# Second normalisation of a two-block kernel spread into the attention batches before it and the coupling net behind it

## The chip, the cores and the metric

The kernel runs on one core of one Trainium2 chip. The metric is the device time of one execution in microseconds (us). A core has TensorE (PE: matrix products, with PEld for its weight loads), VectorE (DVE), ScalarE (ACT), GpSimd (POOL) and SyncE (SP, which issues DMAs here), each with its own instruction stream; they meet on semaphores only.

## What is computed

Sixteen sequences of 256 tokens with 128 features go through two blocks. `_layernorm` has no weights.

```python
x = L0_attn_x                                   # (16, 256, 128), float32
xn = _layernorm(x, axis=-1)
s = _L0_attn_ref(xn, ...)                       # 16 heads of 8, window of 32 keys
g = _silu(_L0_ffn_ref(xn, ...))                 # 8 experts, top 1, capacity 641
x = x + s * g
xn = _layernorm(x, axis=-1)
s = _L1_attn_ref(xn, ...)                       # 16 heads of 8, causal
g = _silu(_L1_ffn_ref(xn, ...))                 # coupling net, below
x = x + s * g

# _L1_ffn_ref: the mean over the tokens of a sequence feeds a small net once,
# then three cycles of
tf = _coupling_net(out, ...)                    # 128 -> 128 -> 64 -> 32 -> 1
combined = 0.7 * gf + 0.3 * tf                  # gf: the net of the mean
coupling = BASE_COUPLING + adaptive_range * (combined - 0.5) * 2.0
out = out + coupling * _twist(out)
```

## The kernel before

Tokens lie in 32 tiles of 128 (`X[:, t, :]`, all in on-chip memory). A **chunk** is 4 tiles, or 2 sequences; there are 8 chunks. A **batch** n is one sequence; there are 16. The program runs in stages, and each engine's stream is written out stage by stage:

1. First normalisation. Per chunk: `statistics` (VectorE, L1176), `inverse_root` (POOL, L491: variance plus epsilon, then power -0.5), `normalise` (VectorE, L1186, into the staging buffer `XNS`), `turn_rows` (TensorE, L619: four transposes into PSUM bank pair `PS[0]`), `keep_columns` (ScalarE, L947: the turned columns into a staging buffer `XTS` and into `XNT`, and the rows from `XNS` into `XN`), `gate_logits` (TensorE, L628). VectorE then works out the routing (L1219 to L1259), and POOL scatters the 32 tiles' rows to their experts' slots in device memory.
2. Window attention of batches 0 to 7, `windowed(0, HALF)`.
3. Eight experts.
4. Window attention of batches 8 to 15, `windowed(HALF, B)`. Meanwhile POOL fetches the expert outputs with 32 indirect DMAs (`fetch`, L515), all eight chunks first, and then per chunk weighs them (L525) and multiplies them with the attention output `SRES` (L530, once that is kept).
5. Second normalisation, per chunk: `Tanh` of the weighed rows (ScalarE, L1129), gate (VectorE, L1420), addition to `X` (POOL, L534), then as in stage 1, with `keep_columns` also summing each sequence's columns into `CTX` (L956).
6. The mean's small net (L900, L934, L938 on TensorE), and the coupling net, whose steps `net_steps` (L187) puts into an order that every engine follows. Chunks are held as two groups p (0: chunks 0, 1, 4, 5; 1: chunks 2, 3, 6, 7), each with two sets (A, B); `load` copies a chunk of `XNT` into the state `U`, `first` to `fourth` are the net's four layers, k counts 3 cycles of 2 sets, 0 to 5. SP swaps the halves of each state by DMA (L464).
7. Causal attention of all 16 batches, with the output.

In `windowed`, a step n does, on VectorE: `largest(n, 0)` (L1286), `divide` parts 2 and 3 of batch n-2 around `turn(n-1, 1)` (L1301), `shift(n, 0)` (L1293), `largest(n, 1)`, `divide` part 0 of batch n-1 (L1268), `shift(n, 1)`, `divide` part 1, `turn(n, 0)`. TensorE does the two halves of the scores (L689, L701), the next batch's qk (L658) and v (L678), `project(n-2)` (L666) and `values(n-1)` (L713, L721). The last step also finishes batches n-1 and n. ScalarE does the exponentials (L1002, L1004), copies qk (L981, L984) and v (L995), and `keep` (L1009) counts `out_taken`. The steps are driven by `each` (L162), with a hardware loop over the middle batches. ScalarE's first `Exp` behind the experts' `Gelu` needs another function table, which is loaded where that instruction stands.

Of the kernel before, what the change touches and what calls it, by code (L numbers as in the profile page):

```python
# [27 lines left out]
P = 128  # L28
# [157 lines left out]

def net_steps():  # L187

    starts = "0load0A 0load1A 1load0A 1load1A 0load0B 0load1B 1load0B 1load1B 0first0 0first1 1first0 0second 1first1 0third 0fourth0 0fourth1"  # L190
# [3 lines left out]
    end = SETS * CYCLES  # L194
    for k in range(end + 1):
        for word in (starts if k == 0 else ends if k == end else goes).split():
# [24 lines left out]
def two_blocks(nc, d, out):  # L221
    ds = bass.ds
    with ExitStack() as ctx:
# [56 lines left out]
        ST = sb("ST", [P, 2, CT, 6])  # L280
        MV = sb("MV", [P, 2, CT, 2])
        VE = sb("VE", [P, 2, CT])
        RS = sb("RS", [P, 2, CT])
# [51 lines left out]
        def spread_values(copy, psV, par, heads, blocks, *func):  # L335

            for hh in heads:
# [22 lines left out]
        norm = [{s: sem(f"n{i}_{s}") for s in ("summed", "stats", "shifted", "scale", "rows", "turned", "cols") + own}  # L361
                for i, own in enumerate((("staged", "kept", "logits", "logits_kept"),
                                         ("weighted", "product", "tanh", "gated", "added")))]
# [15 lines left out]
        HALF = B // 2  # L379

# [101 lines left out]
        def _(pool):  # L482
# [8 lines left out]
            def inverse_root(i, c):  # L491

                m, par = norm[i], c % 2
                pool.wait_ge(m["stats"], c + 1)
                pool.tensor_scalar(VE[:, par, :], MV[:, par, :, 1], EPS, None, ALU.add).then_inc(m["shifted"], 1)
                pool.wait_ge(m["shifted"], c + 1)
                after(pool, m["rows"], c - 1)
                pool.tensor_tensor(RS[:, par, :], VE[:, par, :], powc[:, :], ALU.pow).then_inc(m["scale"], 1)

# [6 lines left out]
            pool.wait_ge(norm[0]["kept"], CHUNKS)  # L506
# [13 lines left out]
            for c in range(CHUNKS):  # L520
                fetch(c)
            for c in range(CHUNKS):
# [3 lines left out]
                                   ).then_inc(norm[1]["weighted"], 1)  # L526
                pool.wait_ge(norm[1]["weighted"], c + 1)
                pool.wait_ge(L0.out_taken, 2 * c + 2)
                Sc = SRES[:, CT * c:CT * c + CT, :]
                pool.tensor_tensor(Sc, Sc, Gc, ALU.mult).then_inc(norm[1]["product"], 1)  # L530
            for c in range(CHUNKS):
                m, par = norm[1], c % 2
                pool.wait_ge(m["gated"], c + 1)
                pool.tensor_tensor(X[:, CT * c:CT * c + CT, :], X[:, CT * c:CT * c + CT, :], SG[:, par, :, :], ALU.add  # L534
                                   ).then_inc(m["added"], 1)
                if c:
                    inverse_root(1, c - 1)
# [979 lines left out]
```

## Time and profile before

| | |
|---|---|
| Time, median of 3 runs | 632.77 us (631.28 to 635.39) |
| Profiled execution | 633.12 us, span 631.3 us |
| TensorE busy (PE) | 506.7 us, 80% |
| VectorE busy | 440.2 us, 70% |
| ScalarE busy | 410.5 us, 65% |
| POOL busy | 245.4 us, 39% |
| Mean granted TensorE clock | 0.92 |
| Second window attention | about 212 to 295 us |
| Second normalisation | about 295 to 324 us |
| Coupling net | about 324 to 399 us |
| Causal attention | about 399 to 631 us |

### The profile page before, as it was taken

What the parts mean: (1) busy time and instruction counts of PE and PEld (TensorE: products, weight loads), DVE (VectorE), ACT (ScalarE), POOL (GpSimd) and SP (SyncE); (2) the same over time, 40 slices, a digit from 0 to 9 for tenths busy, and PEclk for the clock granted to TensorE, in tenths of its full rate; (3) what the DMA queues carried; (4) which work ended last, traced back from release to release, by engine and by line L of the source; (5) the groups of instructions that cost most, each with busy time, mean ns of one, the idle gap of its engine ahead of it and who ended that gap; (6) DMA issues with size and microseconds to landing.
All of it is one profiled execution on the core that took longest, in us unless ns stands there. A gap on an engine that the chain in (4) does not pass through costs nothing.

```text
span 631.3 us, 19827 instructions
## 1 busy us (share of the span) xinstructions
PE 506.7 (80%) x8000; PEld 347.3 (55%) x8000; DVE 440.2 (70%) x854; ACT 410.5 (65%) x1170; POOL 245.4 (39%) x258
## 2 busy tenths in 40 slices
PE   3969875888889778862378999679999999899872
PEld 3957664676777666652232223446665666556641
DVE  6688996121121279975957988498999999999980
ACT  3678993334224599953356778497888878888860
POOL 4337710000000177842820000353666666756623
PEclk9989997899999979976558999599999999999987
DMA  9511120034223122000034540000000000000000
GB/s 258 159 52 54 57 90 3 0 99 132 78 77 100 31 54 57 22 2 1 1 80 96 124 91 10 1 3 2 11 11 10 8 17 8 8 8 15 13 10 25
DMA packets 27419, 29.63 MB, mean 47 GB/s; under 512 B 4833, under 2 KB 19170, under 8 KB 27362
## 3 DMA queue, kind: packets, MB, share of 16 engines
q1 hardware_dynamic: 25314, 24.64, 14.7%
q0 software_dynamic: 2048, 4.20, 2.4%
q8 instruction: 40, 0.66, 0.5%
q14 instruction: 17, 0.14, 0.1%
HBM read 12.84 MB, written 9.70 MB: 36 GB/s over the span
## 4 chain that ended last, share of the span: by engine, by line
PE 54%; DVE 24%; issue 11%; ACT 7%; POOL 2%; DMA 1%; DVEq 0%; POOLq 0%; ACTq 0%
PE ps L815 11%; PE ps L884 7%; PE ps L792 6%; DVE BIG L1346 4%; DVE MX L1335 4%; PE ps L908 4%; PE ps L876 4%; PE ps L713 3%; ACT BIG L1115 3%; DVE BIG L1301 3%; PE ps L721 2%; PE ps L666 2%; DVE MX L1286 2%; PE ps L918 2%; PE ps L922 2%
## 5 line engine op out<-in xcount | busy, mean ns | idle before, releaser
L1057 ACT ACTIVATE PRS<-ps,MX 128x32 f32<-128x32 f32 (+5 forms) x384 | 103.5, 433 | 16.2 <-DVE MX L1335 16.2
L1335 DVE TENSOR_REDUCE MX<-ps 128x4 f32<-128x512 f32 (+7 forms) x128 | 92.0, 738 | 22.6 <-PE ps L798 22.5
L792 PE MATMUL ps<-kz,qy 64*128 64x384 f32 (+7 forms) x512 | 86.0, 449 | 5.6 <-ACT PRS L1057 2.7
L517 POOL DMA_INDIRECT BIG<-y_rows,SLOT x32 | 30.3, 947 | 145.4 <-DMA y_rows<-GATES 135.9
L1115 ACT ACTIVATE BIG<-ps,b 128x336 f32<-128x336 f32 x64 | 32.8, 541 | 56.1 <-PE ps L876 54.3
L815 PE MATMUL ps<-BIG,Vbd 128*32 128x256 f32 (+7 forms) x1024 | 55.3, 294 | 16.3 <-DVE BIG L1346 16.3
L1398 DVE TENSOR_TENSOR GATES<-ps,b 112x384 f32<-112x384 f32 x16 | 8.9, 558 | 82.7 <-PE ps L884 82.7
L1346 DVE STREAM_TRANSPOSE BIG<-PRS 128x512 f32<-128x512 f32 (+2 forms) x96 | 61.2, 664 | 0.2 <-ACT PRS L1057 0.2
L1057 ACT ACTIVATE XNS<-ps,MX 128x256 f32<-128x256 f32 (+1 forms) x128 | 47.9, 526 | 15.7 <-DVE MX L1335 15.7
L792 PEld LDWEIGHTS ps<-kz,qy 64*128 64x128 f32 x512 | 41.6, 190 | 23.0 <-issue 16.7
L550 POOL TENSOR_TENSOR kz<-qkT,cf 128x512 f32<-128x512 f32 x16 | 16.6, 1040 | 95.9 <-ACT qkT L1046 95.9
L815 PE MATMUL ps<-BIG,cf 128*32 128x256 f32 (+7 forms) x1024 | 52.2, 289 | 0.0
L884 PE MATMUL ps<-BIG 128*112 128x128 f32 x384 | 43.9, 274 | 6.1 <-ACT BIG L1115 6.1
L884 PEld LDWEIGHTS ps<-BIG 128*112 128x112 f32 x384 | 42.3, 177 | 10.3 <-issue 5.3
L815 PEld LDWEIGHTS ps<-BIG,Vbd 128*32 128x32 f32 x1024 | 26.9, 110 | 37.2 <-issue 17.3
L1286 DVE TENSOR_REDUCE MX<-ps 128x16 f32<-128x1024 f32 x32 | 38.5, 1203 | 9.5 <-PE ps L701 9.4
L876 PE MATMUL ps<-BIG 128*128 128x336 f32 x128 | 39.4, 461 | 4.0 <-DVE BIG L1393 2.3
L625 PE MATMUL ps<-cf,XNS 128*128 128x128 f32 x64 | 17.7, 432 | 30.4 <-DVE XNS L1193 30.4
L508 POOL DMA_INDIRECT xin_rows<-XN,SLOT x32 | 31.4, 981 | 25.6 <-DVE SLOT L1257 16.2
L1002 ACT ACTIVATE PRS<-ps,MX 128x32 f32<-128x32 f32 (+1 forms) x128 | 28.1, 305 | 19.5 <-DVE PRS L1293 19.1
L561 POOL TENSOR_TENSOR Vbd<-GATES,cf 128x1024 f32<-128x1024 f32 x16 | 34.1, 2130 | 12.1 <-ACT GATES L1065 12.1
L701 PE MATMUL ps<-kz,qy 64*128 64x128 f32 (+1 forms) x512 | 36.7, 287 | 1.5 <-ACT qy L984 1.4
(160 smaller groups left out, 1155.8 us busy)
## 6 DMA issues: line engine op xcount, KB each, us to landing
BIG<-BIG SPq DMA_DIRECT2D x48, 128.0 KB, 2.3
BIG<-in_L_ffn_W_dram SPq DMA_DIRECT2D x16, 256.0 KB, 3.7
xin_rows<-zeros SPq DMA_DIRECT2D x1, 2688.0 KB
BIG<-xin_rows SPq DMA_DIRECT2D x8, 336.0 KB, 5.1
y_rows<-GATES SPq DMA_DIRECT2D x8, 336.0 KB, 2.9
X<-in_L_attn_x_dram SPq DMA_DIRECT2D x4, 512.0 KB, 7.5
out_dram<-OB SPq DMA_DIRECT2D x16, 128.0 KB, 1.8
b<-in_L_ffn_b_dram SPq DMA_DIRECT2D x1, 512.0 KB, 4.6
```

The lines of the kernel that those rows point to most:

```text
L508: pool.indirect_dma_start(xin_rows, bass.IndirectOffsetOnAxis(SLOT[:, t:t + 1], 0), XN[:, t, :], None, bounds_check=TRASH - 1, oob_is_err= ...
L561: pool.tensor_tensor(Vbd[:, par, :, :].rearrange("p k (g h d) -> p (k g) h d", h=HG, d=HD), VS[:, par, :].rearrange("p (k d) -> p k d", d= ...
L701: last = pe.matmul(both, q, kz[r:r + 64, par, :, k0:k0 + kn], start=False, stop=True, skip_group_check=True, tile_position=(r, 0))
L792: pe.matmul(both, q, kz[r:r + 64, par, :, 0:kn], start=(at == 0), stop=False, skip_group_check=True, tile_position=(r, 0))
L815: last = pe.matmul(psO[32 * g:32 * g + 32, part * S + q0:part * S + S], w, PT1[:, par, g, kb, q0:S], start=first and part == 0, stop=True, ...
L876: pe.matmul(PS[1 + (k % 4) // 2][:, k % 2, 0:C2], W1s[:, par, P * f:P * f + P], EBT[:, par, C2 * h:C2 * h + C2], start=True, stop=True).th ...
L884: t = pe.matmul(PS[3][0:ER, h, D * i:D * i + D], HT[:, f, at:at + ER], W2s[:, par, f, :], start=(f == 0), stop=(f == FC - 1))
L1057: last = act.activation(PR1[slot][:, to:to + kn], PS[slot][:, i, src:src + kn], ACT.Exp, bias=MX1[:, slot, j, i, g:g + 1])
L1115: act.activation(HT[:, f, C2 * h:C2 * h + C2], PS[1 + (k % 4) // 2][:, k % 2, 0:C2], ACT.Gelu, bias=b1[:, ds(FC * e + f, 1)]).then_inc(moe ...
L1286: dve.tensor_reduce(MX[:, u, :], PS[u][:, :, :].rearrange("p g (j k) -> p (g j) k", k=64), AX.X, ALU.max, negate=True).then_inc(A.largest_ ...
L1335: a = dve.tensor_reduce(MX1[:, slot, j, :, :], PS[slot][:, :, at:at + 2 * kn].rearrange("p i (g k) -> p i g k", g=2), AX.X, ALU.max, negat ...
L1346: a = dve.transpose(PT1[:, par, :, 0:j + 1, 32 * j:32 * j + 32], PR1[slot][:, 2 * at:2 * at + 4 * kn].rearrange("p (g k q) -> p g k q", g= ...
```

## The change

It does five things.

- The second normalisation of chunks 0 to 5 moves into the steps of batches 10 to 15 of the window attention. On VectorE, behind `turn(n, 0)`, a step of batch n has `normalise` of chunk n-12, `gate` of chunk n-10 and `statistics` of chunk n-11, as far as these exist; the last step also has `statistics(5)` and `normalise(4)` ahead of the last batch's division. ScalarE has one `tanh_of` a step, TensorE turns chunks 0 to 4 in the last step, ahead of and behind the last values, and ScalarE keeps their columns there. The steps of this second attention are written out, without a hardware loop (`unrolled`).
- Chunk 5 is turned behind the net's second matmul, and the normalisation of chunks 6 and 7 stands in the net's first cycle (turned in k = 0 and k = 1); their `load` moves to k = 1. The mean's net is run in two parts, sequences 0 to 11 and 12 to 15.
- POOL's queue is interleaved: fetches of later chunks, weigh, product, add and root of earlier ones, in an order written out by hand. There is one set of statistics buffers per chunk. The tanh, the gated rows and the normalised rows of the second normalisation all go through `XN` instead of staging buffers.
- The first normalisation writes straight to `XN`, the turns wait for half chunks, and ScalarE makes one copy per chunk (columns to `XNT`), from which the gate logits are also computed. The six casts of constants come behind the first `normalise`.
- The exponential of `ebias` (and with it the table load) moves ahead of the second attention, and the net's small constants on VectorE too.

```diff
+def unrolled(begin, end, step):
+    for n in range(begin, end):
+        step(n, (n - begin) % 2, min(n - begin, 2), min(end - 1 - n, 2))
...
-    starts = "0load0A 0load1A 1load0A 1load1A 0load0B 0load1B 1load0B 1load1B 0first0 0first1 1first0 0second 1first1 0third 0fourth0 0fourth1"
+    starts = "0load0A 0load1A 1load0A 1load1A 0load0B 0load1B 0first0 0first1 1first0 0second 1first1 0third 0fourth0 0fourth1"
...
+    late = goes.replace("0second", "0second 1load0B 1load1B")
...
+        TURN_AT = ((0, 0), (0, 1), (1, 0), (1, 1), (0, 0), (0, 1), (1, 1), (1, 1))
+        MEAN_PARTS = (slice(0, 12), slice(12, 16))
...  GpSimd
-            for c in range(CHUNKS):
-                fetch(c)
...
+            fetch(0)
+            fetch(1)
+            for c in (0, 1, 2):
+                fetch(c + 2)
+                weigh(c)
+                product(c)
+            add_gated(0)
+            fetch(5)
+            weigh(3)
+            product(3)
+            add_gated(1)
+            inverse_root(1, 0)
+            fetch(6)
+            weigh(4)
+            product(4)
+            add_gated(2)
+            inverse_root(1, 1)
+            fetch(7)
+            weigh(5)
+            add_gated(3)
+            inverse_root(1, 2)
+            product(5)
+            weigh(6)
+            add_gated(4)
+            inverse_root(1, 3)
+            weigh(7)
+            product(6)
+            add_gated(5)
+            inverse_root(1, 4)
+            inverse_root(1, 5)
+            add_gated(6)
+            inverse_root(1, 6)
+            product(7)
+            add_gated(7)
+            inverse_root(1, 7)
...  TensorE, windowed step
+                    if not left and begin:
+                        pe.wait_ge(A.probs_made, A.U * n + 1)
+                        turn_new(0)
+                        turn_new(1)
                     if not left:
                         project(A, w_out0, n - 1, 1 - par)
                         values(n, par)
+                    if not left and begin:
+                        turn_new(2)
+                        turn_new(3)
+                        pe.wait_ge(norm[1]["cols"], 1)
+                        turn_new(4)
+                    if not left:
                         project(A, w_out0, n, par)
...  TensorE, net
+                if (step, p, k, s) == ("first", 0, 0, 1):
+                    pe.wait_ge(norm[1]["cols"], 2)
+                    turn_new(5)
...
+                if (step, p, k, s) == ("fourth", 0, 0, 1):
+                    pe.wait_ge(norm[1]["cols"], 4)
+                    turn_new(6)
+                if (step, p, k) == ("second", 0, 1):
+                    pe.wait_ge(ffn[1]["g3"], 1)
+                    turn_new(7)
...  ScalarE, windowed step
                     probs(n, par, 1)
+                    if begin and n >= HALF + 1:
+                        tanh_of(n - HALF - 1)
+                    if not left and begin:
+                        keep_new(0)
+                        keep_new(1)
                     if not left:
                         keep(n - 1, 1 - par)
+                    if not left and begin:
+                        tanh_of(7)
+                        keep_new(2)
+                        keep_new(3)
+                        keep_new(4)
...  VectorE, windowed step
                     turn(n, par, 0)
+                    c = n - HALF - 2
+                    if begin and c >= 0:
+                        if c >= 2:
+                            normalise(1, c - 2)
+                        gate(c)
+                        if c >= 1:
+                            statistics(1, c - 1)
                     if not left:
                         divide(A, n - 1, 1 - par, 2)
                         turn(n, par, 1)
                         divide(A, n - 1, 1 - par, 3)
+                    if not left and begin:
+                        statistics(1, 5)
+                        normalise(1, 4)
...  VectorE, net
+                if (step, p, k, s) == ("load", 0, 0, 1):
+                    normalise(1, 5)
+                if (step, p, k, s) == ("load", 1, 0, 1):
+                    gate(6)
+                if (step, p, k, s) == ("load", 0, 1, 0):
+                    statistics(1, 6)
+                    gate(7)
+                if (step, p, k, s) == ("load", 0, 1, 1):
+                    normalise(1, 6)
+                    statistics(1, 7)
+                if (step, p, k) == ("second", 0, 0):
+                    normalise(1, 7)
```

`product(c)` waits for the attention outputs of both of its batches (`out_taken` 2c+2), `gate(c)` for `tanh_of(c)` and `product(c)`, `statistics(c)` for `add_gated(c)`, `normalise(c)` for `inverse_root(1, c)`.

## Rows read from the trace of the kernel before

**Rows 1.** Busy time by stage: window, length, then busy us (instructions) per engine.
```profile
core 0: us, PE busy (x) PEld busy (x) DVE busy (x) ACT busy (x) POOL busy (x), PEclk, DMA share, GB/s
210.00:278.00 68.00, 53.93 (x1400) 43.74 (x1398) 52.76 (x69) 56.38 (x162) 45.01 (x45) 0.94 0.14 38
...
295.00:324.00 29.00, 9.16 (x34) 6.00 (x34) 24.50 (x106) 11.28 (x41) 22.55 (x27) 0.50 0.00 0
324.00:345.00 21.00, 19.36 (x46) 5.37 (x45) 11.84 (x29) 12.15 (x20) 0.00 (x0) 0.81 0.58 125
```
**Rows 2.** The chain that ended last: start, us, what; two batches, the net's third cycle.
```profile
267.42 1.11 DVE MX L1286
...
275.46 1.11 DVE MX L1286
...
346.19 1.96 PE ps L908 x4
```
**Rows 3.** Busy time by engine in one batch's length of the attention.
```profile
254.00:262.00 8.00, 6.80 (x196) 5.64 (x196) 7.27 (x11) 7.35 (x23) 7.04 (x7) 1.00 0.13 33
```
**Rows 4.** Timeline of VectorE: three last divisions, and their wait for value products.
```profile
264.89 0.45 DVE L1268 STREAM_TRANSPOSE DT<-ps 128x256 f32<-128x256 f32 x1 [0.65 <-PE ps L721]
...
283.05 0.45 DVE L1268 STREAM_TRANSPOSE DT<-ps 128x256 f32<-128x256 f32 x1 [2.71 <-PE ps L721]
...
291.72 0.45 DVE L1268 STREAM_TRANSPOSE DT<-ps 128x256 f32<-128x256 f32 x1 [4.09 <-PE ps L721]
```
**Rows 5.** Timelines of TensorE and VectorE in the first normalisation.
```profile
11.63 1.11 PE L625 MATMUL ps<-cf,XNS 128*128 128x128 f32 x4 [1.02 <-DVE XNS L1193]
...
17.01 1.11 PE L625 MATMUL ps<-cf,XNS 128*128 128x128 f32 x4 [0.31 <-DVE XNS L1193]
...
31.39 0.19 DVE L1215 COPY OB<-ps 128x32 f32<-128x32 f32 x1 [1.51 <-PE ps L633]
```
**Rows 6.** Timeline of ScalarE at the start of the second attention.
```profile
213.97 0.84 ACT L981 ACTIVATE kz<-ps,cf 128x256 f32<-128x256 f32 x2 [6.76 <-PE ps L658]
...
221.20 1.28 ACT L1002 ACT_TABLE_LOAD   x1
```
**Rows 7.** TensorE after that load, and its granted clock in three short stretches.
```profile
224.10 0.61 PE L689 MATMUL ps<-maskw,ident 64*128 64x512 bf16 x2 [3.66 <-ACT PRS L1004]
...
222.00:224.00 2.00, 0.00 (x0) 0.64 0.24 66
...
274.00:276.00 2.00, 0.09 (x2) 1.00 0.00 0
...
278.00:280.00 2.00, 1.60 (x23) 0.50 0.00 0
```
**Rows 8.** Timeline of VectorE in the second normalisation: first normalise, then one whole chunk.
```profile
301.60 2.06 DVE L1193 TENSOR_SCALAR XNS<-X,MV,RS 128x128 f32<-128x128 f32 x4
303.58 0.68 DVE L1420 SCALAR_TENSOR_TENSOR GATES<-GATES,BIG 128x512 f32<-128x512 f32 x1
304.18 0.86 DVE L1179 BATCH_NORM_STATS2 ST<-X 128x6 f32<-128x128 f32 x4
...
305.37 1.09 DVE L1193 TENSOR_SCALAR XNS<-X,MV,RS 128x128 f32<-128x128 f32 x4
```
**Rows 9.** Timeline of POOL: first fetch, first weigh and product, an addition, a root.
```profile
217.88 0.99 POOL L517 DMA_INDIRECT BIG<-y_rows,SLOT  x1 [135.91 <-DMA y_rows<-GATES]
...
257.64 1.05 POOL L525 TENSOR_TENSOR BIG<-BIG,PROB 128x512 f32<-128x512 f32 x1
258.77 1.28 POOL L530 TENSOR_TENSOR BIG<-BIG 128x512 f32<-128x512 f32 x1
...
301.55 1.25 POOL L534 TENSOR_TENSOR X<-X,GATES 128x512 f32<-128x512 f32 x1
...
303.08 1.03 POOL L498 TENSOR_TENSOR RS<-VE,powc 128x4 f32<-128x4 f32 x1
```
**Rows 10.** Timelines of TensorE and VectorE at the start of the net.
```profile
324.13 2.08 PE L908 MATMUL ps<-BIG,cn_w 128*128 128x512 f32 x2
...
331.27 0.18 DVE L1436 TENSOR_SCALAR AB<-GA 128x16 f32<-128x16 f32 x1 [4.85 <-ACT GA L1168]
```

More of the change, by code:

```diff
@@ L194, in net_steps @@
     end = SETS * CYCLES
+    late = goes.replace("0second", "0second 1load0B 1load1B")
     for k in range(end + 1):
-        for word in (starts if k == 0 else ends if k == end else goes).split():
+        for word in (starts if k == 0 else late if k == 1 else ends if k == end else goes).split():
             p, step = int(word[0]), word[1:].rstrip("01AB'")
@@ L360, in two_blocks @@
         zero_filled = sem("zero_filled")
-        norm = [{s: sem(f"n{i}_{s}") for s in ("summed", "stats", "shifted", "scale", "rows", "turned", "cols") + own}
-                for i, own in enumerate((("staged", "kept", "logits", "logits_kept"),
-                                         ("weighted", "product", "tanh", "gated", "added")))]
+        norm = [{s: sem(f"n{i}_{s}") for s in ("summed", "stats", "shifted", "scale", "turned", "cols") + own}
+                for i, own in enumerate((("half", "logits", "logits_kept"),
+                                         ("weighted", "product", "tanh", "gated", "added", "rows")))]
         route = {s: sem(f"r_{s}") for s in ("vec", "shifted", "exp", "onehot", "counts", "tail", "slots")}
@@ L505, in _ @@
             pool.wait_ge(zero_filled, 2 * 16)
-            pool.wait_ge(norm[0]["kept"], CHUNKS)
+            pool.wait_ge(norm[0]["half"], 2 * CHUNKS)
             for t in range(TILES):
@@ L518, in fetch, with weigh @@
                                             ).then_inc(gathered[c], 16)
-            for c in range(CHUNKS):
-                fetch(c)
-            for c in range(CHUNKS):
+            def weigh(c):
                 Gc = G[:, CT * c:CT * c + CT, :]
@@ L618, in _, with turn_rows, turn_new @@
         def _(pe):
-            def turn_rows(i, c):
-                m, par = norm[i], c % 2
-                pe.wait_ge(m["rows"], c + 1)
+            def turn_rows(c):
+                m, par = norm[0], c % 2
                 after(pe, m["cols"], c - 1)
                 for t in range(CT):
-                    last = pe.transpose(PS[0][:, par, P * t:P * t + P], XNS[:, par, t, :], const["ident"])
+                    if t % 2 == 0:
+                        pe.wait_ge(m["half"], 2 * c + t // 2 + 1)
+                    last = pe.transpose(PS[0][:, par, P * t:P * t + P], XN[:, CT * c + t, :], const["ident"])
+                last.then_inc(m["turned"], 1)
+            def turn_new(c):
+                m, (i, half) = norm[1], TURN_AT[c]
+                pe.wait_ge(m["rows"], c + 1)
+                for t in range(CT):
+                    last = pe.transpose(PS[i][:, half, P * t:P * t + P], XN[:, CT * c + t, :], const["ident"])
                 last.then_inc(m["turned"], 1)
@@ L1201, in _ @@
                     statistics(0, c)
+                if 0 < c <= CHUNKS:
+                    normalise(0, c - 1)
                 if c == 1:
@@ L1322, in step @@
                         divide(A, n - 1, 1 - par, 3)
+                    if not left and begin:
+                        statistics(1, 5)
+                        normalise(1, 4)
+                    if not left:
                         for part in range(4):
                             divide(A, n, par, part)
-                each(dve, begin, end, step)
+                if begin:
+                    unrolled(begin, end, step)
+                else:
+                    each(dve, begin, end, step)
             def causal():
```

243 lines of the change are left out of this document (135 added, 108 removed).

## The prediction, made before the change was timed

> **What bounds the kernel now.** I read the busy time by stage first [rows 1]. In the second window attention (210 to 278, and its tail) VectorE is busy 52.8 of 68 us and ScalarE 56.4, none of them full: it is held by a loop between engines. Then come 29 us in which VectorE works 24.5 and TensorE 9.2: the second normalisation, alone on the path. Then the coupling net, where TensorE is busy 19.4 of the first 21 us and sets the pace. The chain that ended last [rows 2] starts a batch every 8.04 us, from one largest(n, 0) on VectorE to the next (267.42, 275.46); it goes from VectorE's last division to TensorE's projection and value products and back. In that loop VectorE has 7.3 of 8 us of work [rows 3] and waits only 0.65 us, for the value products [rows 4]. So work added to VectorE inside the loop is paid nearly in full, except in its long waits: 4.09 us before the last batch's division [rows 4] and 4.85 us at the start of the net [rows 10].
>
> **The change, part by part.** The sum is made on the profiled execution, 633.12 us (span 631.3); the median of the runs is 632.77, 0.35 lower, and the prediction is moved by that.
>
> *First normalisation (-0.6).* With the casts behind the first normalise and half chunks turned as they come, the second turn starts some 0.2 us before 11.63; VectorE still has the casts to do ahead of it. From there TensorE is the bound, with one gap of 0.31 that closes [rows 5]. The two copies of three that ScalarE loses lay beside TensorE. The routing on VectorE starts when the last logits arrive (31.39) and moves as a whole: 0.2 + 0.3 and a tenth for the handoff. Bounds 0 and -1.1 (a whole turn earlier).
>
> *Exp table ahead of the attention (-1.3).* The load of 1.28 us at 221.20 stands on the chain between VectorE's shift and the first exponentials. Moved behind the experts it runs in a wait of 6.76 us for the first qk [rows 6]; without that cover it would cost what it costs now. Bounds 0 and -1.3.
>
> *Clock after that wait (-0.8).* TensorE idled 3.66 us before 224.10, and its granted clock fell to 0.5 [rows 7]. Its scores and projections then took about twice as long, on the chain about 2.0 us. The wait shrinks to 2.4 us, but a wait of about 2 us before 276 was also followed by a fall, so I take 40% of 2.0. Bounds 0 and -2.0.
>
> *Chunk work in the attention (+13.6).* By the stage where it stands alone now [rows 8]: gate 0.60 (303.58 to 304.18), statistics 1.19 (to 305.37), normalise 1.01: 2.8 us a chunk. Batch 10 gets a gate (0.6), batch 11 a gate and statistics (1.8), batches 12 to 15 all three (4 x 2.8 = 11.2), each behind turn(n, 0), where VectorE has no slack: 13.6. The wait of 0.65 does not cover it, since it starts anew from VectorE's own last division. statistics(5) and normalise(4), 2.2 us, fall into the wait of 4.09: free; 2.2 without it. Tanh and copies on ScalarE, half a microsecond a piece, fit beside the 2.8 us by which VectorE now holds it up. The net's constants move from one wait of VectorE into another. Bounds 12 and 15.
>
> *POOL's new order (+1.6).* VectorE's first inserted normalise waits for scale(0), and ahead of that root POOL has 24 gathers at 1.25 us (32 of them fill 217.88 to 257.6), four weigh and product pairs of 2.36, two additions of 1.25 and the root, 1.3 (302.8 to 304.1) [rows 9]: 217.3 + 30 + 9.4 + 2.5 + 1.3 = 260.5. VectorE gets there at 259.3 - 2.7 + 2.4 = 259.0: 1.6 us, during which scores and exponentials of the next batch wait behind it too. Later roots come 2 to 6 us early by the same count, as each batch has grown by 2.8. Bounds 0 and +3.
>
> *VectorE and POOL at once (+1.0).* The first normalise beside an addition of POOL took 2.06 us, the next ones 1.09 [rows 8]. I let one in five of the inserted instructions meet one. Bounds 0 and +5 (five normalises at the higher rate).
>
> *Clock in the longer batches (+3.0).* After a full insert TensorE waits 2.8 us longer for its projection, 3.7 us in all; 3.66 brought the clock down [rows 7]. At the lower clock VectorE waits 2.71 us for the value products, not 0.65 [rows 4]: +2.06 a batch. The fall comes partway through, so I take 1.4 for batches 13 and 14 and half of that for 12, less 0.5 in batch 15, which ran low already. Bounds 0 and +6. The Trainium skill's page "TensorE: Matmul & The Clock Gate", section "Why this matters for your kernels", warns against idle gaps between bursts of matmuls, as the rate drops back; by it all three batches pay in full, 6.2 us where the sum has 3.0. The rows around 222 agree with it.
>
> *What goes away (-27.7).* Now values(15) end at 291.7 and the net's first matmul starts at 324.13 [rows 4, 10]: 32.4 us. Behind values(15) come three turns (3 x 1.1 [rows 5]), the projection, 0.7, and handoffs, 0.7: 4.7 us. What the net loads is there by then, chunks 0 and 1 since batch 15. Bounds -28.4 and -25 (if each copy of a turn is waited for).
>
> *The net's first two cycles (+1.0).* Now 324.13 to 347.2 [rows 2, 10], 23.1 us. Three turns come in, 3.3 us of TensorE. Against it TensorE enters busy: a clock of 0.81 over 21 us [rows 1] is 8 us at the low level, 4 us lost, of which I win 2.3 back. VectorE gets 6.6 us of chunk work there, into its wait of 4.85 and the 1.5 us that it has free in each cycle. Bounds -1 and +6.
>
> Sum: -0.6 - 1.3 - 0.8 + 13.6 + 1.6 + 1.0 + 3.0 - 27.7 + 1.0 = -10.2, and 632.8 - 10.2 = **622.6 us**.
>
> **Rivals.**
> 1. *The clock holds* in the longer batches: 3.0 goes, 0.4 comes back because POOL's roots are then less early: 620. For it: TensorE still has 6.8 us of work in each 10.9. Against it: falls after waits of 3.66 and about 2 us.
> 2. *The clock stays down* through batches 11 to 14: 4 x 2.06 = 8.2 for 3.0: 627.8. For it: 278 to 280 is at 0.5 and the next values still ran slow. Against it: at that level TensorE has work for the whole batch, and after the fall at 222 a busy TensorE had 1.00 again over 254 to 262 [rows 3].
> 3. *VectorE becomes the bound of the net's first cycle.* Turn 6 waits for gate(6), addition, statistics, root, product(7), gate(7) and normalise(6), one behind the other over two engines. By rows 8 and 9 they end 8 us after the net's first matmul, and turn 6 is due some 9 us after it: a margin of 1 us. If it is gone, +6 stands for +1: 627.6.
> 4. *On the other side: VectorE and POOL block each other.* If every inserted instruction runs at 2.06 for 1.01, the 13.6 doubles and takes the place of the +1.0: 635.2. It decides from 11.2 us of surcharge on, 80% of the inserted time. For it: the first normalise. Against it: the next ones, and 32 gathers at an even 1.25 us beside VectorE's fullest stretch. The page "SBUF — State Buffer" of the Trainium skill, section "Who interferes with whom", says that the two share a pair of ports which one of them holds for a whole instruction; by it each overlap costs what the 2.06 shows.
> 5. *It does not overlap*: POOL's roots come late in every batch and VectorE stands, so that the work is only moved. Each microsecond of POOL's lateness costs one. I count it with 4.
>
> **How the numbers follow.** The forecast (618 to 626.4) has 0.58, rival 1 0.10, rival 2 0.11, rival 3 0.13, rivals 4 and 5 0.08. A change of 1%, 6.3 us, is about what a measurement of this kernel can tell from none: faster is under 626.5, slower over 639.1. Faster: 0.58 + 0.10 and 0.04 from the lower ends of 2 and 3. Slower: 0.05, from 4 and 5 beyond their price. The rest is 0.23. The range goes down by the 3.0 of the clock, 2.0 of the net's term and 2 of waits and ports that may cost nothing, to 615.5, and up by 3 for the clock and 5 for the net, to 630.5; outside are most of rival 4 and combinations of several bounds.
>
> **What would show it.** VectorE starts largest(n, 0) some 10.8 to 12.5 us apart in batches 13 to 15; it waits about 1.6 us for POOL's root in batch 12 and never again; the granted clock is near 0.75 over 255 to 295; no table load stands at 220; values(15) end near 308, the net's first matmul starts near 313 and its third cycle near 337. It is wrong if an insert costs much less than 2.8 us, so that the loop had slack which I did not see, or much more; if the clock never falls; if turns 6 and 7 stand waiting for VectorE; or if TensorE, whose eight batches are now written out, waits for its instructions. The batches that were written out before ran at the same 8.04 us as the others.

## The result, and the profile after

| | before | after | ratio [95% interval] |
|---|---|---|---|
| median of the runs | 632.75 us (630.86 to 635.39, 10 runs) | 627.22 us (623.0 to 632.68, 10 runs) | 0.9912 [0.9885, 0.9939] |
| profiled execution, its span | 633.12 us, 631.3 us | 631.85 us, 630.0 us | |
| the changed kernel once more (first experiment) | 632.2 us | 624.53 us (620.86 to 632.36, 7 runs) | 0.9854 [0.9826, 0.9882] |

The forecast was 622.6 us in a range of 615.5 to 630.5. The change brought 5.5 us, not 10.2. The 0.72 had been given to a gain of over 1%; 0.9% lies just within the 1% to which 0.23 had been given, and the second measurement, 1.5%, outside it. Executions of the changed kernel spread over 10 us with their mean granted clock (span 623.1 at 0.941, 630.0 at 0.925), and the profiled one is at the long end, so that between the two traces there are only 1.3 us. Medians and ranges count every execution, while ratios leave out those in a slow state, here all that are over 1.5% above the fastest of their kernel.

Busy time by stage of the kernel after, as in [rows 1, 3]: length, then busy us (instructions) of TensorE, its weight loads, VectorE, ScalarE, POOL; then granted clock, DMA share, GB/s.
```profile
210.00:276.00 66.00, 49.46 (x1244) 39.84 (x1246) 49.70 (x86) 49.19 (x144) 48.78 (x49) 0.90 0.14 38
254.00:262.00 8.00, 6.05 (x114) 4.95 (x114) 5.76 (x10) 3.57 (x12) 7.02 (x9) 0.79 0.11 28
276.00:314.00 38.00, 21.44 (x375) 17.44 (x372) 30.50 (x80) 16.89 (x57) 15.03 (x17) 0.69 0.02 5
314.00:335.00 21.00, 17.36 (x59) 6.29 (x57) 16.83 (x52) 14.74 (x35) 7.42 (x9) 0.92 0.47 101
335.00:356.00 21.00, 20.04 (x41) 5.63 (x42) 14.04 (x28) 10.70 (x20) 0.00 (x0) 0.76 0.41 87
```
The stage of 29 us in which VectorE worked alone is gone. In its place the attention is longer, with a granted clock of 0.79 over 254 to 262 where it had 1.00 and of 0.69 over its second part. The net starts at a higher clock (0.92 for 0.81) and with more work on VectorE (16.8 us for 11.8), but runs its second 21 us at 0.76.

The chain that ended last, as in [rows 2]: start, us, what.
```profile
265.46 1.11 DVE MX L1419
279.89 1.11 DVE MX L1419
292.61 1.11 DVE MX L1419
...
342.85 2.00 PE ps L984 x2
```
Batches are 14.4 and 12.7 us apart instead of 8.04. A cycle of the net is here, as in the prediction, one value of k, so that the third is k = 2. It starts at 342.85. Before, the group at 346.19 in [rows 2] holds the last first layer of the cycle ahead of it too, and the third cycle starts at 347.2: 4.3 us have been won there, though the net's first matmul starts 10.2 us earlier (below).

Timelines of VectorE: its wait for the value products, as in [rows 4].
```profile
260.13 0.45 DVE L1401 STREAM_TRANSPOSE DT<-ps 128x256 f32<-128x256 f32 x1 [2.24 <-PE ps L772]
...
273.06 0.45 DVE L1401 STREAM_TRANSPOSE DT<-ps 128x256 f32<-128x256 f32 x1 [2.71 <-PE ps L772]
...
300.21 0.45 DVE L1401 STREAM_TRANSPOSE DT<-ps 128x256 f32<-128x256 f32 x1 [2.71 <-PE ps L772]
...
311.51 0.45 DVE L1401 STREAM_TRANSPOSE DT<-ps 128x256 f32<-128x256 f32 x1 [2.03 <-PE ps L772]
```
0.65 us became 2.24 to 2.71 in four batches running (the last of them had 2.71 before as well). TensorE before two of its projections, and its clock in the second, in columns as above:
```profile
255.95 1.06 PE L717 MATMUL ps<-w_out,oT 128*128 128x128 f32 x4 [4.11 <-DVE oT L1412]
...
268.41 1.22 PE L717 MATMUL ps<-w_out,oT 128*128 128x128 f32 x4 [3.66 <-DVE oT L1412]
...
268.00:270.00 2.00, 1.59 (x22) 1.36 (x26) 2.00 (x4) 0.74 (x5) 2.00 (x2) 0.50 0.00 0
```
In the batches before 275 us the kernel before waited 0.84 to 0.92 us there.

First normalisation, last logits copied by VectorE, as in [rows 5]; ScalarE and TensorE around the start of the second attention, as in [rows 6, 7], with the clock of one short stretch.
```profile
30.78 0.19 DVE L1348 COPY OB<-ps 128x32 f32<-128x32 f32 x1 [1.52 <-PE ps L684]
...
206.17 1.28 ACT L1228 ACT_TABLE_LOAD   x1
...
213.52 0.84 ACT L1075 ACTIVATE kz<-ps,cf 128x256 f32<-128x256 f32 x2 [5.24 <-PE ps L709]
...
222.24 0.61 PE L740 MATMUL ps<-maskw,ident 64*128 64x512 bf16 x2 [2.23 <-ACT PRS L1098]
...
222.00:224.00 2.00, 1.76 (x16) 1.67 (x18) 1.33 (x2) 1.94 (x8) 1.52 (x2) 0.51 0.24 66
```
31.39 became 30.78; the table load lies ahead of a wait that stays; TensorE waits 2.23 us instead of 3.66, and its clock still falls to 0.51.

VectorE's inserted work, as in [rows 8], and POOL's sum and root, as in [rows 9].
```profile
240.42 1.12 DVE L1327 SCALAR_TENSOR_TENSOR XN<-XN,BIG 128x512 f32<-128x512 f32 x1
...
251.72 0.87 DVE L1304 BATCH_NORM_STATS2 ST<-X 128x6 f32<-128x128 f32 x4 [1.17 <-POOL X L544]
...
262.58 1.09 DVE L1315 TENSOR_SCALAR XN<-X,MV,RS 128x128 f32<-128x128 f32 x4
...
275.51 2.59 DVE L1315 TENSOR_SCALAR XN<-X,MV,RS 128x128 f32<-128x128 f32 x4
...
249.97 1.72 POOL L544 TENSOR_TENSOR X<-X,XN 128x512 f32<-128x512 f32 x1
...
260.51 1.05 POOL L507 TENSOR_TENSOR RS<-VE,powc 128x4 f32<-128x4 f32 x1
```
The root is done at 261.56 and VectorE comes for it at 262.58: no wait there. The wait is a batch earlier, 1.17 us for POOL's sum of chunk 0.

The start of the net, as in [rows 10], TensorE and then VectorE.
```profile
311.36 1.53 PE L676 MATMUL ps<-cf,XN 128*128 128x128 f32 x12
...
313.89 1.88 PE L984 MATMUL ps<-BIG,cn_w 128*128 128x512 f32 x4
...
324.95 1.09 PE L676 MATMUL ps<-cf,XN 128*128 128x128 f32 x4 [2.08 <-DVE XN L1315]
...
335.96 1.12 PE L984 MATMUL ps<-BIG,cn_w 128*128 128x512 f32 x2 [1.53 <-DVE BIG L1572]
```
```profile
317.74 0.87 DVE L1304 BATCH_NORM_STATS2 ST<-X 128x6 f32<-128x128 f32 x4 [1.16 <-POOL X L544]
...
321.80 0.69 DVE L1327 SCALAR_TENSOR_TENSOR XN<-XN,BIG 128x512 f32<-128x512 f32 x1 [2.77 <-POOL BIG L539]
322.75 2.05 DVE L1315 TENSOR_SCALAR XN<-X,MV,RS 128x128 f32<-128x128 f32 x4
...
335.49 0.75 DVE L1572 COPY BIG<-XNT 128x512 f32<-128x512 f32 x2
```
TensorE waits for VectorE twice, 2.08 us for turn 6 and 1.53 for the copy of chunk 6; VectorE waits for POOL twice and then has no gap until the copies of chunks 6 and 7 at 335.49.

Two lengths carry the rest. A is from turn(10, 0) to VectorE's last division (its read of values(15)). N is from the start of the net's first matmul to its last first-layer matmul, there to the start of the second of its two instructions.

| | profiled span | A | N |
|---|---|---|---|
| before | 631.3 | 49.6 | 62.9 |
| after | 630.0 | 72.1 | 71.5 |
| unchanged, once more | 630.6 | 72.0 | 71.5 |

### The profile page after: what moved, and what is told of

It reads as the page before. It is cut to its first block, busy times and chain, and to the rows that moved or that the text cites. A ratio compares the mean times of both kernels' runs of the same rounds, so it can differ in the third digit from the quotient of the medians.

```text
span 630.0 us, 19725 instructions
## 1 busy us (share of the span) xinstructions
PE 511.8 (81%) x8006; PEld 351.9 (56%) x8006; DVE 442.1 (70%) x857; ACT 401.9 (64%) x1157; POOL 246.6 (39%) x258
## 4 chain that ended last, share of the span: by engine, by line
PE 51%; DVE 25%; issue 10%; POOL 6%; ACT 5%; DMA 1%; DVEq 0%; POOLq 0%; ACTq 0%
PE ps L879 11%; PE ps L948 7%; PE ps L856 7%; DVE MX L1482 5%; DVE BIG L1493 5%; PE ps L940 4%; PE ps L984 3%; POOL BIG L526 3%; ACT BIG L1223 3%; PE ps L764 3%; DVE BIG L1434 2%; PE ps L772 2%; PE ps L684 2%; PE ps L1002 2%; PE ps L717 2%
## 5 line engine op out<-in xcount | busy, mean ns | idle before, releaser
L856 PEld LDWEIGHTS ps<-kz,qy 64*128 64x128 f32 x512 | 41.8, 191 | 22.4 <-issue 16.9
L1096 ACT ACTIVATE PRS<-ps,MX 128x32 f32<-128x32 f32 (+1 forms) x128 | 28.2, 307 | 30.0 <-DVE PRS L1426 29.7
L717 PE MATMUL ps<-w_out,oT 128*128 128x128 f32 x64 | 14.5, 362 | 35.1 <-DVE oT L1412 35.1
L752 PEld LDWEIGHTS ps<-kz,qy 64*128 64x128 f32 x512 | 37.2, 206 | 3.1 <-ACT qy L1078 2.1
```

The costliest lines, as they stand in the source:

```text
L752: last = pe.matmul(both, q, kz[r:r + 64, par, :, k0:k0 + kn], start=False, stop=True, skip_group_check=True, tile_position=(r, 0))
L856: pe.matmul(both, q, kz[r:r + 64, par, :, 0:kn], start=(at == 0), stop=False, skip_group_check=True, tile_position=(r, 0))
```

## The experiments

In all of them the time is compared with the kernel before on the same chip.

**The changed kernel again.**

> The changed kernel once more, unedited, beside the three below: the base for their differences. 624 to 631 us with a spread of some 8 us, the time going with the mean granted clock of the run, as before (623.0 us at 0.94, 632.7 at 0.925).

624.53 us, 0.9854 [0.9826, 0.9882]. The base for differences is thus known to some 3 us only (627.2 and 624.5). The two traces are steadier: A and N came out alike within 0.1 us, but both are of long executions. In the later traces with an unchanged attention A lies between 70.4 and 72.2, since the clock does not fall in the same batches each time; N was 71.5 in each of the three traces with an unchanged net, one of them of an execution with a mean clock of 0.944. Where a difference of medians is small, A (to some 2 us) and N decide below, for the executions that were profiled.

**The first normalisation alone**, on the kernel before.
```diff
-XNS[:, par, t, :], X[:, CT * c + t, :], MV[...]   # then a copy to XN by ScalarE
+XN[:, CT * c + t, :], X[:, CT * c + t, :], MV[...]
...
-pe.wait_ge(m["staged"], c + 1)
+pe.wait_ge(m["cols"], c + 1)
```

> The kernel before with the first normalisation's part of the change alone (half-chunk turns straight from the kept rows, one copy per chunk, casts behind the first normalise). My account (TensorE's turns and logits bound this stage): the last logits arrive 0.4 to 0.6 us earlier, 31.39 becomes about 30.9, and everything behind moves by that. Rival (ScalarE's two extra copies per chunk were on the path): two copies of 0.5 us in 8 chunks, up to 4 us earlier. Time: -0.5 us by the first, -4 by the second.

631.41 us, 0.9988 [0.9973, 1.0003]. Timeline of VectorE, last logits:
```profile
30.75 0.19 DVE L1219 COPY OB<-ps 128x32 f32<-128x32 f32 x1 [1.51 <-PE ps L640]
```
0.64 us earlier than before, for 0.4 to 0.6 expected. A gain of 4 us is excluded.

**The exp table alone**, on the kernel before.
```diff
 each(act, 0, EXPERTS, expert)
+act.wait_ge(second_in, 16 * N_SECOND)
+act.activation(ebias[:, :], ebias[:, :], ACT.Exp).then_inc(bias_made, 1)
 windowed(HALF, B)
```

> The kernel before with only the exponential of the bias, and with it the table load, moved ahead of the second attention. My account: the first inner step loses the 1.28 us of the load, and TensorE's following operations are slow for less long: batch 8's turn(8, 0) starts 1.3 us earlier and batch 9's 2.2 us earlier, -2.2 us in all. Rival (the load only hid another wait, or the clock falls as it did): 0 to -1.3 us.

629.93 us, 0.9970 [0.9947, 0.9994]: 2.5 us less by the medians. turn(8, 0) starts at 222.04 instead of 224.08, but in this trace ScalarE's first copy of the attention came 0.70 earlier already (213.27 for 213.97), which the edit does not explain. From there turn(8, 0) is 1.34 us earlier and turn(9, 0) 2.25, for 1.3 and 2.2 expected: the load and the clock behind it are priced as forecast. The interval, 0.4 to 3.3 us, does not exclude the rival's price by itself.

**POOL's product of chunk 7 earlier**, on the changed kernel.
```diff
+product(7)
 add_gated(6)
 inverse_root(1, 6)
-product(7)
 add_gated(7)
```

> The changed kernel with POOL's product(7) ahead of add_gated(6) and inverse_root(1, 6), nothing else. Theory A (the net's first cycles became VectorE's, and VectorE stands behind POOL's order): its wait of 2.77 us before gate(7) goes, the chain of VectorE up to the loads of chunks 6 and 7 (335.5 us) ends about 2.5 us earlier, TensorE's waits of 2.08 and 1.53 us there shrink, and the time falls by 2.5 us, or by up to 6 if the granted clock then does not fall at 338. Rival B (the net's cycles are held by TensorE's clock and the swaps' transfers whatever VectorE does): VectorE's chain ends earlier but the third cycle starts where it did, 0 to -0.5 us.

631.40 us, 0.9966 [0.994, 0.9991]: no gain. Timelines of POOL and VectorE:
```profile
315.21 2.94 POOL L539 TENSOR_TENSOR BIG<-BIG 128x512 f32<-128x512 f32 x1 [4.93 <-ACT BIG L1103]
...
319.41 0.87 DVE L1304 BATCH_NORM_STATS2 ST<-X 128x6 f32<-128x128 f32 x4 [2.39 <-POOL X L544]
```
The wait of 2.77 us went and came back as 2.39 plus 1.20 for a root: POOL's product now fell beside VectorE's busiest stretch and took 2.94 us for 1.26. The copies of chunks 6 and 7 came 21.2 us after the net's first matmul, for 21.6, and the third cycle 28.2, for 28.9. VectorE's chain did not end 2.5 us earlier, as both theories had it, so that the run decides between neither.

**The clock in the attention.** Extra matmuls (bf16, 256 columns, into a part of PSUM that nothing reads) in TensorE's waits: 102 in the steps of batches 8 and 11 to 15, and 30 in the last step ahead of the projection of batch 14, 132 in all.
```diff
 scores(n, par, 1)
+if begin:
+    fill({8: 10, 11: 8, 12: 20, 13: 20, 14: 24, 15: 20}.get(n, 0), max(n - 2, HALF))
 if age == 2:
     project(A, w_out0, n - 2, par)
...
 turn_new(1)
+fill(30, n - 1)
```

> The changed kernel with idle-time matmuls (bfloat16, 256 columns, into a part of a PSUM bank that nothing reads) put into TensorE's waits ahead of the projections of batches 9 to 14, so that its waits in the longer batches shrink from 3.7 us and more to about 2 us. Theory A (the fall of the granted clock in these waits costs 2 us in each of batches 11 to 14): the clock stays at 1.00 over 250 to 310, VectorE's waits for the value products go back from 2.2 to 2.7 us to about 0.65, and the values of the last batch end 5 to 7 us earlier than in the changed kernel. Rival (the clock is not on the path, VectorE's insertions alone set the pace; or the added matmuls are in the way of the projection): 0, or slower by up to 2 us.

618.50 us (613.68 to 627.03, 6 runs), 0.9738 [0.9704, 0.9772]. Windows of the changed kernel and of this one, columns as above, and VectorE's wait:
```profile
255.00:295.00 40.00, 25.37 (x520) 20.30 (x520) 32.43 (x70) 21.21 (x61) 28.02 (x30) 0.73 0.07 18
```
```profile
255.00:295.00 40.00, 32.99 (x692) 26.75 (x693) 36.00 (x78) 23.29 (x69) 30.31 (x31) 0.91 0.08 21
...
282.49 0.45 DVE L1415 STREAM_TRANSPOSE DT<-ps 128x256 f32<-128x256 f32 x1 [0.64 <-PE ps L783]
```
A is 65.1 instead of 72.1, and the waits for values(10) to values(15) add up to 6.2 us instead of 13.0: they account for all of it, while the work inserted on VectorE takes 16.9 us for 17.0. N stays at 71.5. So the clock cost the changed attention 7 us. It did not stay at 1.00, as expected, but at 0.91 over these 40 us.

**The clock in the net.** The same with 10 extra matmuls before turn 6 and 6 before each of the two first layers of group 1 in the second cycle (those of chunks 6 and 7), and none in the attention.
```diff
+fill_net(10)
 pe.wait_ge(norm[1]["cols"], 4)
 turn_new(6)
```

> The changed kernel, with extra matmuls only at two places of the net's first two cycles: 10 of 256 columns ahead of the wait for turn 6 (2.08 us of TensorE's waiting in the changed kernel) and 6 ahead of the first layer of the second cycle of set 1. If the loss in the net (third cycle 29.0 us after the first matmul instead of 23.1, and the third cycle itself 12.8 instead of 10.1) is made by the granted clock that falls in these waits (0.50 over 338 to 348), the third cycle keeps 10 to 11 us and the kernel is 2 to 4 us faster than the changed one (about 623 to 625 where the changed one has 627). If VectorE is the bound there and the clock only follows, less than 1 us changes.

630.34 us, 0.9968 [0.9942, 0.9993]: not faster, and N grew to 73.8. Timeline of TensorE:
```profile
336.34 1.88 PE L997 MATMUL ps<-BIG,cn_w 128*128 128x512 f32 x2 [2.89 <-DVE BIG L1586]
```
With a full clock after turn 6 TensorE ran ahead of VectorE, then waited 2.89 us instead of 1.53, and its clock fell behind that wait. The copies stood where they had stood, 21.6 us after the net's first matmul. The account by the clock alone had put the kernel at 623 to 625 us, the other at less than 1 us of change; that it would be slower, N by 2.3 us, neither had.

**VectorE's part in the net, first cut**: the work on chunks 6 and 7 on 8 columns.
```diff
-a = dve.tensor_scalar(XN[:, CT * c + t, :], X[:, CT * c + t, :], MV[...]
+a = dve.tensor_scalar(XN[:, CT * c + t, 0:few], X[:, CT * c + t, 0:few], MV[...]
```

> The changed kernel, but VectorE's statistics, normalisations and gates of chunks 6 and 7 (six groups of operations in the net's first two cycles) take 8 columns in place of all, so those of the computation's columns are left out; every semaphore stays. By their rows they hold about 9 us of VectorE in the net's first two cycles. If VectorE is the bound of these cycles, the third cycle begins 4 to 7 us earlier than in the changed kernel (23 to 25 us after the net's first matmul) and the time falls by as much. If the waits for GpSimd's sums and roots, or the falling clock, set them, the third cycle moves by less than 2 us.

626.68 us, 0.9888 [0.9848, 0.9928]; N 68.9, so -2.6. Timeline of VectorE:
```profile
321.92 1.82 DVE L1317 TENSOR_SCALAR XN<-X,MV,RS 128x8 f32<-128x8 f32 x4
...
326.95 0.86 DVE L1317 TENSOR_SCALAR XN<-X,MV,RS 128x8 f32<-128x8 f32 x4
...
333.67 0.76 DVE L1577 COPY BIG<-XNT 128x512 f32<-128x512 f32 x2
```
The cut was a poor one: four normalisations of 8 columns take 0.86 us, of 128 columns 1.10. The copies came 19.1 us after the net's first matmul instead of 21.6, by what was cut. The third cycle began 27.0 us after it, 1.9 earlier than in the changed kernel. That is not the 4 to 7 of a bound by VectorE, and inside the less than 2 of its rival, so that this cut does not decide between them. TensorE waited only 0.29 us for turn 6, but 1.96 for the copies, and ran at half clock behind that wait.

**Two orders**: POOL adds chunk 0 ahead of weighing chunk 2, and VectorE copies chunks 6 and 7 ahead of its coupling product for group 0 (`0second`).
```diff
 for c in (0, 1, 2):
     fetch(c + 2)
+    if c == 2:
+        add_gated(0)
     weigh(c)
     product(c)
-add_gated(0)
...
-late = goes.replace("0second", "0second 1load0B 1load1B")
+late = goes.replace("0second", "1load0B 1load1B 0second")
```

> The changed kernel with two orders changed: GpSimd adds chunk 0 ahead of weighing chunk 2 (VectorE waited 1.17 us for that sum in batch 11), and VectorE loads chunks 6 and 7 ahead of the second layer of set 0 in the net's second cycle (they were copied at 335.5, behind a coupling product of 1.95 us). If single waits add up to the loss, 1 us from batch 11 and 1 to 2 us at the first layer of the second cycle: 2 to 3 us faster than the changed kernel. If VectorE is the bound of the net's first cycles, only the 1 us of batch 11 comes, or nothing.

622.62 us (619.39 to 623.1, 5 runs), 0.9836 [0.9811, 0.9861]. N is 65.4 instead of 71.5, A 68.3 instead of 72.1. Timeline of TensorE, and two windows of the net:
```profile
329.01 1.12 PE L985 MATMUL ps<-BIG,cn_w 128*128 128x512 f32 x2
...
333.69 1.12 PE L985 MATMUL ps<-BIG,cn_w 128*128 128x512 f32 x2
...
308.00:329.00 21.00, 17.92 (x62) 6.75 (x61) 16.83 (x54) 14.51 (x37) 7.41 (x9) 0.92 0.46 99
329.00:350.00 21.00, 21.00 (x62) 5.84 (x60) 19.64 (x40) 15.38 (x27) 0.00 (x0) 1.00 0.59 128
```
The copies start 20.0 us after the net's first matmul (308.31) instead of 21.6, the wait of 1.53 before the first layer is gone, and with it the fall of the clock: 1.00 where the changed kernel had 0.76. Up to the copies VectorE's work in the net stands at the same distances from the first matmul in both traces, so the 6.1 us in N go with the order of the copies: 1.6 us of order bought 6.1 in N. In the attention VectorE's inserts take 13.7 us for 17.0: the wait for POOL's sum and the long normalisation of 2.59 us are gone. Other traces with an unchanged attention lack that wait too, so that not all of the 3.8 in A is the order's. By the ratios this kernel is 0.2 to 0.8% ahead of the two measurements of the changed kernel, and overlaps the nearer one. The medians differ by 1.9 to 4.6 us where the profiled spans differ by 11.7; what the orders are worth in an execution of middling length is thus less certain than what they did in these traces.

**All together**: the extra matmuls of both kinds and the two orders, each edited as above.

> The changed kernel with the extra matmuls both in the attention (which alone took 8 to 9 us from it) and in the net, and the two orders of GpSimd and VectorE changed. If clock and waits are separate causes: 8.7 us from the attention, 2 to 4 from the net's clock, 1 to 3 from the orders: 612 to 616 us where the changed kernel has 627. If the net's first cycles are bound by VectorE, only the attention's part comes: 618.

620.81 us, 0.9808 [0.9778, 0.9838]. A 63.0, but N 70.6. Timeline of TensorE:
```profile
324.87 1.12 PE L1001 MATMUL ps<-BIG,cn_w 128*128 128x512 f32 x2 [1.30 <-DVE BIG L1590]
...
330.59 2.08 PE L1001 MATMUL ps<-BIG,cn_w 128*128 128x512 f32 x2
```
The extra matmuls in the net brought back the wait for the copy (1.30 us) and the half clock (2.08 for 1.13). At 620.81 us it is slower than either expectation (612 to 616, or 618).

**The same without those in the net.**
```diff
-fill_net(10)
-fill_net(6)
```

> The changed kernel with the extra matmuls in TensorE's waits of the attention only, GpSimd's sum of chunk 0 earlier, and VectorE's copies of chunks 6 and 7 ahead of the second layer; no extra matmuls in the net. With the net's matmuls added, TensorE ran ahead of VectorE, waited 1.30 us for the copy of chunk 6 and its clock fell over 326 to 336; without them, but with the copies earlier, the wait was gone and the clock held. If VectorE is the bound of these cycles and a half clock in TensorE's slack there costs nothing, this one is the fastest: 612 to 617 us. If extra matmuls anywhere help, it is slower than the kernel with all of them (620.8).

617.30 us (614.06 to 622.33, 6 runs), 0.9786 [0.9745, 0.9827]; A 64.6, N 65.3, profiled span 612.6 us, the shortest of all, and at the edge of the 612 to 617 expected. Both parts hold together in it. Against the extra matmuls in the attention alone (0.9738) the intervals overlap, so which of the two is the faster isn't settled; both beat the kernel before by some 2 to 3%. Timeline of VectorE, batch 12:
```profile
259.38 1.11 DVE L1330 TENSOR_SCALAR XN<-X,MV,RS 128x128 f32<-128x128 f32 x4 [1.74 <-POOL RS L507]
```
Here is the wait for POOL's root that was forecast: with the clock and the wait for the sum gone from batch 11, VectorE is early enough to meet it.

**VectorE's part, second cut**: on top of the two orders, one operation of 8 columns for each step of chunks 6 and 7.
```diff
-for t in range(CT):
+for t in range(1 if late else CT):
```

> The changed kernel with GpSimd's sum of chunk 0 and VectorE's copies earlier (622.6 us; its third net cycle began 25.4 us after the net's first matmul), and VectorE's work on chunks 6 and 7 cut to one operation of 8 columns for each step, with the rest of that computation left out. The first cut, to 8 columns with all operations kept, took only 2.3 us off VectorE because four small operations cost 0.86 for 1.10. This one takes some 5 us off. If VectorE bounds the net's first cycles: third cycle 21 to 22.5 us after the first matmul, and 2.5 to 4 us faster than 622.6. If GpSimd's sums, roots and products or TensorE bound them: less than 1 us.

620.0 us, 0.9815 [0.9783, 0.9848]; N 62.3, against 65.4. Timelines of TensorE, then VectorE:
```profile
312.21 1.88 PE L985 MATMUL ps<-BIG,cn_w 128*128 128x512 f32 x4
...
334.51 1.12 PE L985 MATMUL ps<-BIG,cn_w 128*128 128x512 f32 x2
...
318.70 0.17 DVE L1334 SCALAR_TENSOR_TENSOR XN<-XN,BIG 128x8 f32<-128x8 f32 x1 [2.78 <-POOL BIG L539]
319.12 1.23 DVE L1319 TENSOR_SCALAR XN<-X,MV,RS 128x8 f32<-128x8 f32 x1
...
327.81 0.42 DVE L1579 COPY BIG<-XNT 128x512 f32<-128x512 f32 x1
```
POOL's sum beside that one normalisation:
```profile
318.94 1.38 POOL L544 TENSOR_TENSOR X<-X,XN 128x512 f32<-128x512 f32 x1 [0.36 <-DVE XN L1334]
```
The third cycle begins 22.3 us after the first matmul, in the 21 to 22.5 that a bound by VectorE had predicted; N is then below the 62.9 of before. VectorE's waits for POOL stayed (1.15 and 2.78 us); what went is its own work, TensorE's wait for turn 6 (2.08 us with the two orders alone), and the half clock behind that wait (1.00 over 312 to 333). The time is 2.6 us less by the medians, as expected, but the intervals overlap.

**POOL's part**: product 7 and sums 6 and 7 on 8 columns.
```diff
 if c >= 6:
+    Xc, Yc = Xc[:, 0, 0:8], Yc[:, 0, 0:8]
```

> The changed kernel with GpSimd's product of chunk 7 and sums of chunks 6 and 7 on 8 columns (that part of the computation is left out); VectorE keeps all its work. If VectorE's waits for GpSimd (1.16 us before the statistics of chunk 6, 2.77 before the gate of chunk 7) and the collision (its normalisation of chunk 6 took 2.05 us for 1.10) are part of the bound, the copies of chunks 6 and 7 start 3 to 4 us earlier after the net's first matmul than 21.6 us, and the kernel is 2 to 4 us faster than the changed one. If they lie in slack: no change.

625.93 us, 0.9898 [0.9868, 0.9927], which can't be told from the changed kernel; N is 68.4 instead of 71.5, the span 627.9. Timeline of VectorE:
```profile
320.90 1.11 DVE L1319 TENSOR_SCALAR XN<-X,MV,RS 128x128 f32<-128x128 f32 x4
...
332.70 0.75 DVE L1576 COPY BIG<-XNT 128x512 f32<-128x512 f32 x2
```
Normalising chunk 6 took 1.11 us again, not 2.05, the waits for POOL shrank, and the copies start 18.6 us after the first matmul (314.15) instead of 21.6. So POOL's work is on the same path. The copies moved by the 3 to 4 us expected; the 2 to 4 us in the time are too small to be seen against the two medians of the changed kernel.

## Why the prediction was right in part, step by step

On the profiled executions the terms can be checked one by one:

| term | predicted | measured | read from |
|---|---|---|---|
| first normalisation | -0.6 | -0.6 | 31.39 to 30.78 |
| exp table | -1.3 | -1.3 | turn(8, 0) 1.9 earlier, less 0.6 |
| clock after that wait | -0.8 | -0.8 | turn(10, 0) 2.7 earlier, less 1.9 |
| chunk work, POOL's order, collisions | +16.2 | +17.0 | the inserts: 1.05, 3.26, 2.81, 4.31, 2.79, 2.79 |
| clock in the longer batches | +3.0 | +5.6 | waits for values(10) to (14): 10.95 for 5.38 |
| what goes away | -27.7 | -30.0 | values(15) to first matmul: 32.4 to 2.4 |
| net | +1.0 | +8.6 | N: 62.9 to 71.5 |
| after the net | 0 | +0.3 | |
| sum | -10.2 | -1.2 | spans 631.3 and 630.0 |

The inserts are the gaps between turn(n, 0) and largest that follows, less the 0.97 us of before; the table's small remainder is rounding. By the trace the sum was 9 us short, and the profiled execution, 631.85 us, lies outside the range. That the median of 627.2 lies within it is in part luck: it rests on a spread between executions that the sum does not contain.

**What held.** The loop of the attention had no slack: each insert was paid, 2.8 us a chunk. The 2.2 us of statistics(5) and normalise(4) in the wait before the last division were free: from turn(15, 0) to that division it is 9.8 us for 7.2, no more than batch 15's own insert adds. The first normalisation and the table load came out by themselves, in one run each; that the first three rows agree to 0.1 us is closer than traces repeat, as the attention's start alone moved by 0.7 in one of them.

**POOL's order (+1.6 for a wait for the root in batch 12)** missed its place. The wait came a batch earlier, 1.17 us for the sum of chunk 0, and together with the clock it made VectorE late enough for the root (261.56 against 262.58). The mechanism was right where these two are gone: 1.74 us in the last variant of the attention.

**Collisions (+1.0)**: 0.6 on two gates and 1.5 on one normalisation (2.59 for 1.09), about 2 us in all, twice what was forecast and far from the 11.2 at which rival 4 decides.

**Clock in the longer batches (+3.0)** was mis-sized. I had it fall partway through a batch and gave 1.4; it cost 1.5, 2.1 and 1.9 us in three batches running, and 7 us came back when it was taken out, as the batch that ran low before the change was cured too. TensorE's waits of 4.11 us before 255.95 and of 3.66 us before 268.41 were each followed by a granted clock of 0.5. The rule of the Trainium skill that stood beside my number (page "TensorE: Matmul & The Clock Gate", section "Why this matters for your kernels") had given 6.2; the 5.6 of the trace agree with it.

**What goes away (-27.7)** was too cautious by 2.3: the three last turns, reckoned at 1.1 us each, had their input ready and ran as one group of 1.5 us.

**The net's first two cycles (+1.0)** is the step that failed, and at 7.6 us it took more than any other; it accounts for most of the 9.0 between -10.2 and -1.2. Its own sign was met: the prediction was to be wrong if turn 6 stood waiting for VectorE, and it did, for 2.08 us. I had put 6.6 us of chunk work into a wait of 4.85 and some slack, and reckoned that what turn 6 waits for ends 8 us after the net's first matmul, a microsecond before the turn is due. It was due at 9.0 and VectorE's normalise(6) ended at 10.9 (324.80). But that work can't be laid into a wait at will: the steps of chunks 6 and 7 are a chain over POOL and VectorE, as rival 3 had it, in which VectorE waits 3.9 us itself; from 321.80 on it has no gap, and the copies of chunks 6 and 7 stand at the end of that, at 335.49.

By the runs the 8.6 us of N are: VectorE's chunk work, with TensorE's wait for turn 6 and the clock that fell behind it, 3.1 (N 65.4 to 62.3); and the order of the copies, with the clock that fell behind the wait for them, 6.1 (71.5 to 65.4); less 0.6, since without both N is shorter than before. How much of each is the clock and how much the wait no run separates: extra matmuls ahead of the waits held the clock in one place and lost it in the next. POOL's products and sums, 3.1 on the changed kernel, are part of the same chain and don't come on top. Rival 3 had its mechanism right, and with +6 for +1 its price was too low. It left out that a TensorE made to wait in the net also loses its clock: the third cycle took 12.8 us for 10.1.

**Why the median gained 5.5** where the traces differ by 1.3 goes with the mean granted clock, as said above. Which of the falls are missing in the shorter executions no trace shows; this stays open.

## What to carry to other kernels

Work moved from a lonely stage into a loop that has no slack costs its full price plus what it does to the other engines: here 17 us of inserts made TensorE wait some 3 us longer before its projections, and its half clock added 7 us. Before moving work under another stage, look at who comes to wait and for how long, and put the copy or the sum that the waiting engine needs at the front of its producer's queue: 1.6 us of order gave 6 us in the net of the traces. Filling waits with spare matmuls helped in the attention, where VectorE waits for TensorE's products in every batch. In the net, where VectorE sets the pace, it only moved the wait to a worse place.

## What was not expected of the hardware

- Spare matmuls as a cover for the clock: 132 bf16 products of 256 columns that nobody reads took 6 to 9 us off the kernel (624.5 and 627.2 to 618.5).
- Small VectorE operations are nearly all fixed cost: a normalisation of 128x8 took 0.22 us, one of 128x128 0.27 (0.86 and 1.10 for four).
- A meeting of POOL and VectorE costs either of them: POOL's product 2.94 us for 1.26, its sum 1.72 for 1.26, VectorE's four normalisations 2.59 and 2.05 for 1.09, a gate 1.12 for 0.68. Even four normalisations of 8 columns took 1.82 beside POOL's sum (0.86 without), so it is not the amount of data that meets. A single one of 8 columns, started at 319.12, ended at 320.35, and POOL's sum beside it at 320.32. The page "SBUF — State Buffer" of the Trainium skill, section "Who interferes with whom", speaks of a lock held for a whole instruction; the 1.82 and these two ends agree with it.
